# The causal mask moved from TensorE's matmuls to VectorE's additions, in a macaron layer of attention and routed experts

### What is the reference?

```python
def ffn(x, ...):
    q, k, v = heads(x @ w_qkv)                        # 16 heads of 8
    scores = einsum('bhqd,bhkd->bhqk', q, k) / sqrt(8)
    scores = where(causal, scores, finfo.min)
    o = merge(softmax(scores) @ v) @ w_o
    h = layernorm(x + o, g1, b1)
    probs = softmax(h @ wg); topv, topi = top_k(probs, 2)
    w = one_hot_weights(topv / topv.sum(-1), topi)
    h1 = gelu(einsum('bsd,edf->ebsf', h, w1) + bb1)
    y = einsum('ebsf,efd->ebsd', h1, w2) + bb2
    return layernorm(h + einsum('ebsd,bse->bsd', y, w), g2, b2)

x = x + 0.5 * ffn(layernorm(x), ...)
x = x + dilated_attention(layernorm(x))               # rate 4, segments of 64
x = x + 0.5 * ffn(layernorm(x), ...)
```

### What was edited?

The matmuls that add the mask are gone. VectorE adds `causal` to the two diagonal blocks while it moves them to an SBUF tile `masked`, takes the maximum of the unmasked block out of PSUM, and then gives the pair of banks free; when both pairs are through, it takes the maxima of the diagonal blocks from `masked`. SBUF for `masked` is found in other places: `h_rows` keeps 5 jobs, not 6; a few start-up tiles are merged or lie in the buffer `weights`, whose first load therefore waits until the zeros are written out.

```diff
-KEPT = 6
+KEPT = 5
...
-        part_max = sb("part_max", [P, 3, 4, GROUPS])
+        part_max, masked = sb("part_max", [P, 3, 4, GROUPS]), sb("masked", [P, 2, 2, 2, P])
...
+        bb1_rows, zeros = weights[0:E * FC, 0, 0:P], weights[:, 1, 0:D]
...
                 if (s, t) == (0, 0):
                     sp.wait_ge(packed_in, 16 * PACKED)
+                    sp.wait_ge(zeroed, 32)
...
                     for i in (2 * a, 2 * a + 1):
                         rows = slice(32 * i, 32 * i + SLOT)
-                        pe.matmul(ps_quad[:, i, S:3 * P], q4[rows, par, j, at:at + P], k4[rows, par, j, at:at + P],
-                                  start=False, stop=True, tile_position=(32 * i, 0), skip_group_check=True)
-                for a in range(2):
-                    for i in (2 * a, 2 * a + 1):
-                        mm = pe.matmul(ps_quad[:, i, P:3 * P], ident_bf[:, :],
-                                       causal[:, :].unsqueeze(1).broadcast_to([P, 2, P]), start=False, stop=True,
-                                       skip_group_check=True)
+                        mm = pe.matmul(ps_quad[:, i, S:3 * P], q4[rows, par, j, at:at + P],
+                                       k4[rows, par, j, at:at + P], start=False, stop=True,
+                                       tile_position=(32 * i, 0), skip_group_check=True)
                     mm.then_inc(pair_full[a], 1)
...
             def scores(n, j):
                 for a in range(2):
                     heads = slice(2 * a, 2 * a + 2)
                     pair_used(dve, ("scores", n, j), a)
-                    dve.tensor_reduce(part_max[:, :, heads, j].rearrange("p c i -> p i c"),
-                                      ps_quad[:, heads, 0:3 * P].rearrange("p i (c k) -> p i c k", c=3), AX.X, ALU.max
+                    if maxima_done[a]:
+                        dve.wait_ge(dve_done, maxima_done[a])
+                    dve.tensor_tensor(masked[:, a, :, :, :],
+                                      ps_quad[:, heads, P:3 * P].rearrange("p i (c k) -> p i c k", c=2),
+                                      causal[:, :].unsqueeze(1).unsqueeze(1).broadcast_to([P, 2, 2, P]), ALU.add)
+                    dve.tensor_reduce(part_max[:, 0, heads, j], ps_quad[:, heads, 0:P], AX.X, ALU.max
                                       ).then_inc(pair_free[a], 1)
+                for a in range(2):
+                    heads = slice(2 * a, 2 * a + 2)
+                    pair_emptied(dve, ("scores", n, j), a)
+                    step(dve.tensor_reduce(part_max[:, 1:3, heads, j].rearrange("p c i -> p i c"),
+                                           masked[:, a, :, :, :], AX.X, ALU.max))
+                    maxima_done[a] = count[0]
                 if j == GROUPS - 1:
                     if n:
                         full(dve, ("shift", n - 1))
-                    for a in range(2):
-                        pair_emptied(dve, ("scores", n, j), a)
+                    settle()
```

More of the change, by code:

```diff
@@ L158, in build @@
         wqkv, wo, wgate = sb("wqkv", [P, 3 * D]), sb("wo", [P, D]), sb("wgate", [P, E])
-        bb1_rows, bb1_t = sb("bb1_rows", [E * FC, P]), sb("bb1_t", [P, E * FC])
+        bb1_t = sb("bb1_t", [P, E * FC])
         g1_row, b1_row = sb("g1_row", [P, D]), sb("b1_row", [P, D])
-        g2_row, b2_row = sb("g2_row", [P, D]), sb("b2_row", [P, D])
         g2_half, b2_half = sb("g2_half", [P, D]), sb("b2_half", [P, D])
@@ L168, in build @@
         phase_of = sb("phase_of", [P, RATE])
-        zeros = sb("zeros", [P, D])
         xs = sb("xs", [P, CHUNKS * TT, D])
@@ L289, in _ @@
             sp.dma_start(wgate[:, :], wg).then_inc(small_in, 16)
-            sp.dma_start(bb1_rows[:, :], bb1.rearrange("e (c p) -> (e c) p", p=P)).then_inc(small_in, 16)
-            for row, given in ((g1_row, g1), (b1_row, b1), (g2_row, g2), (b2_row, b2)):
+            sp.dma_start(bb1_rows, bb1.rearrange("e (c p) -> (e c) p", p=P)).then_inc(small_in, 16)
+            for row, given in ((g1_row, g1), (b1_row, b1), (g2_half, g2), (b2_half, b2)):
                 sp.dma_start(row[:, :], given.rearrange("(a n) -> a n", a=1).broadcast_to([P, D])
@@ L309, in pack @@
                     sp.dma_start(sorted_h[i].rearrange("(t p) d -> p t d", p=P),
-                                 zeros[:, :].unsqueeze(1).broadcast_to([P, TILES, D])).then_inc(zeroed, 16)
+                                 zeros.unsqueeze(1).broadcast_to([P, TILES, D])).then_inc(zeroed, 16)
             def spread(m, which):
@@ L582, in _ @@
             pe.wait_ge(const_dve, CONSTANTS_DVE)
-            pe.transpose(ps_quad[:, 0, 0:E * FC], bb1_rows[:, :], ident[0:E * FC, 0:E * FC]).then_inc(bias_turned, 1)
+            pe.transpose(ps_quad[:, 0, 0:E * FC], bb1_rows, ident[0:E * FC, 0:E * FC]).then_inc(bias_turned, 1)
             pe.wait_ge(bias_ready, 1)
@@ L672, in _ @@
             sc.wait_ge(small_in, 16 * SMALL)
-            sc.activation(g2_half[:, :], g2_row[:, :], ACT.Copy, scale=0.5)
-            sc.activation(b2_half[:, :], b2_row[:, :], ACT.Copy, scale=0.5)
+            sc.activation(g2_half[:, :], g2_half[:, :], ACT.Copy, scale=0.5)
+            sc.activation(b2_half[:, :], b2_half[:, :], ACT.Copy, scale=0.5)
             sc.wait_ge(bias_turned, 1)
@@ L685, in _ @@
         def _(dve):
-            count = [0]
+            count, maxima_done = [0], [0, 0]
             def step(ins):
@@ L1051, in _ @@
             pool.memset(ones_bf[:, :], 1.0)
-            pool.memset(zeros[:, :], 0.0)
+            pool.memset(zeros, 0.0)
             pool.memset(power[:, :], -0.5)
```

### What did one profiled run look like?

How to read it: one execution, slowest core, us unless ns; L and a number is a source line. 1 busy time by engine, 2 the same in 40 slices (tenths; PEclk the granted TensorE clock), 3 DMA queues, 4 the chain that set the end, 5 groups by cost and what they waited for, 6 DMA issues and landing times. The chain is left out here.

```text
span 1224.4 us, 29447 instructions
## 1 busy us (share of the span) xinstructions
PE 1057.8 (86%) x11041; PEld 850.3 (69%) x11041; DVE 668.5 (55%) x2097; ACT 641.3 (52%) x1377; POOL 569.1 (46%) x708
## 2 busy tenths in 40 slices
PE   1689898899999999999999999999999998776560
PEld 0555566678777777878787777878787787776560
DVE  4445656555556773676556773677556754340413
ACT  1033333466666566666566656666566667453230
POOL 1022334513555536554654536464655556544315
PEclk9598888899999899999999899999999999898795
DMA  5077010636474635564464535564464755677651
GB/s 112 9 149 170 6 35 20 187 113 191 145 207 134 168 115 153 162 186 144 127 190 132 157 110 159 160 190 145 126 197 134 202 162 174 198 253 253 186 207 43
DMA packets 116467, 180.98 MB, mean 148 GB/s; under 512 B 12360, under 2 KB 79464, under 8 KB 116328
## 3 DMA queue, kind: packets, MB, share of 16 engines
q1 hardware_dynamic: 108136, 162.32, 46.0%
q0 software_dynamic: 8192, 16.79, 4.5%
HBM read 145.10 MB, written 38.68 MB: 150 GB/s over the span
## 5 line engine op out<-in xcount | busy, mean ns | idle before, releaser
L748 DVE TENSOR_REDUCE part_max<-ps_quad 128x6 f32<-128x768 f32 x256 | 233.0, 952 | 155.2 <-PE ps_quad L417 155.2
L618 ACT ACTIVATE probs<-ps_quad 128x768 f32<-128x768 f32 x256 | 196.3, 809 | 208.6 <-PE ps_quad L443 208.3
L654 ACT ACTIVATE act<-ps_ring,weights 128x128 f32<-128x128 f32 x736 | 204.8, 379 | 110.1 <-PE ps_ring L537 109.3
L972 POOL TENSOR_SCALAR_AFFINE_SELECT probs<-probs 128x512 f32<-128x512 f32 x256 | 161.8, 646 | 215.4 <-ACT probs L618 212.0
L537 PE MATMUL ps_ring<-tile_t,weights 128*128 128x128 f32 x1472 | 208.8, 289 | 24.8 <-DVE tile_y L877 16.3
L537 PEld LDWEIGHTS ps_ring<-tile_t,weights 128*128 128x128 f32 x1472 | 188.3, 201 | 42.3 <-issue 37.1
L546 PE MATMUL ps_ring<-weights,act 128*128 128x128 f32 x1472 | 201.0, 283 | 7.2 <-DVE tile_y L877 3.8
L546 PEld LDWEIGHTS ps_ring<-weights,act 128*128 128x128 f32 x1472 | 181.5, 195 | 23.8 <-issue 15.8
L977 POOL TENSOR_TENSOR rstd<-var_eps,power 128x4 f32<-128x4 f32 x56 | 57.9, 1034 | 266.6 <-DVE var_eps L704 266.6
L1030 POOL DMA_INDIRECT picked<-sorted_outputs,place x128 | 123.9, 968 | 76.1 <-issue 75.9
L1017 POOL DMA_INDIRECT sorted_rows<-h_rows,place x128 | 124.7, 974 | 51.1 <-issue 34.0
(11 more groups left out here) (130 smaller groups left out, 1354.5 us busy)
## 6 DMA issues: line engine op xcount, KB each, us to landing
weights<-expert_weights SPq DMA_DIRECT2D x184, 578.0 KB, 5.0
tile_rows<-sorted_rows SPq DMA_DIRECT2D x56, 192.0 KB, 5.3
sorted_outputs<-tile_y SPq DMA_DIRECT2D x56, 192.0 KB, 2.1
query_key_parts<-qk SPq DMA_DIRECT2D x32, 256.0 KB, 2.0
k<-query_key_parts SPq DMA_DIRECT2D x64, 64.0 KB
q<-query_key_parts SPq DMA_DIRECT2D x64, 64.0 KB
sorted_rows<-zeros SPq DMA_DIRECT2D x2, 1472.0 KB, 10.8
xs<-in_L_attn_x SPq DMA_DIRECT2D x8, 256.0 KB, 6.5
```

The costliest lines, as they stand in the source:

```text
L618: sc.activation(probs[:, r % PROBS, 2 * a:2 * a + 2, :], ps_quad[:, 2 * a:2 * a + 2, 0:3 * P], ACT.Exp, scale=HD ** -0.5).then_inc(pair_fr ...
L654: ins = sc.activation(act[:, k % ACTS, f, :], bank(use)[:, f * P:(f + 1) * P], ACT.Gelu_apprx_tanh, bias=weights[:, k % WEIGHTS, 2 * F + f ...
L748: dve.tensor_reduce(part_max[:, :, heads, j].rearrange("p c i -> p i c"), ps_quad[:, heads, 0:3 * P].rearrange("p i (c k) -> p i c k", c=3 ...
L972: pool.affine_select(out=both, in_=both, compare_op=ALU.is_ge, fill=0.0, base=0, pattern=[[0, 2], [0, 2], [1, P]], channel_multiplier=-1). ...
```

### How fast was the old version?

| | before |
|---|---|
| time, median of 3 runs | 1231.56 us (1230.25 to 1233.14) |
| the profiled execution | 1226.21 us, span 1224.4 us |
| TensorE (PE) busy | 1057.8 us, 86% |
| weight loads (PEld) | 850.3 us, 69% |
| VectorE (DVE) busy | 668.5 us, 55% |
| ScalarE (ACT) busy | 641.3 us, 52% |
| GpSimd (POOL) busy | 569.1 us, 46% |
| mean granted TensorE clock | 0.93 |

### Faster or slower?

The edit cost 1.1% of the run time.

| | before | after |
|---|---|---|
| time, median | 1232.99 us (10 runs) | 1245.46 us (10 runs) |
| ratio, 95% interval | | 1.0112 [1.0088, 1.0137] |
| span of the profiled execution | 1224.4 us | 1241.2 us |
| TensorE busy | 1057.8 us | 1034.4 us |
| VectorE busy | 668.5 us | 826.8 us |

The change makes the kernel slower by 1.1%. TensorE has 512 matmuls fewer and its busy time falls by only 23 us; ScalarE and GpSimd are unchanged within 1 us.

What follows compares the result with a forecast made beforehand. The prediction took TensorE to bound the kernel where the change acts. From 1231.6 us it took 57.6 for the mask matmuls and added 15 for VectorE's delays, giving 1189 us, with a range of 1168 to 1219 us.

Steps and rivals of the forecast that it cites:

- VectorE's delays: Deferred reduces, 1.4 us a piece, ahead of expert outputs and normalisations in VectorE's order: charged 15 us where normalisation and routing crowd.
- The mask matmuls' saving: Four mask matmuls removed in each of 128 scores pieces, 0.45 us a piece, 57.6 us.
- nearly all on the path: At the scores pieces, nearly all of the 57.6 us of removed mask matmuls was to shorten the run.
- four ring banks: Ring banks were to absorb most of the delay from the deferred reduces, except where normalisation and routing crowd together.
- Room on VectorE: At 12 scores pieces in 100 us, VectorE gains some 19 us on 64, about 87% of a shortened stretch.
- VectorE's durations: In a scores piece, per pair of heads: addition 683 ns, reduce of 256 about 400, reduce of 512 from SBUF about 680.
- The 205 us: VectorE's added work over all scores pieces, each going from 1.9 to about 3.5 us.
- The banks' hold: A pair of banks of scores is held about 1.1 us where it was 0.95; the first pair can begin earlier.
- The buffers: The smaller ring of kept rows and the zero buffer sharing memory with the weights should cost nothing.
- The rival in the prediction: VectorE bounds crowded halves; TensorE waits 0.6 us a piece for ring banks and shifts: about 1251 us; slower had chance 0.10.

Runs made afterwards that it cites:

- both masks: The changed kernel with the mask matmuls put back and VectorE's work as in the change: 1281.87 us, ratio to before 1.0422.
- VectorE made lighter: The kernel without any mask on the scores, with VectorE's reduce of 768 elements cut to the first 256: 1158.75 us, ratio to before 0.9425.

### Why was the prediction wrong?

The forecast was 1189 us, faster. The kernel took 1245.5 us, slower by 1.12% [0.88%, 1.37%]. The sum was 1231.6 - 57.6 for the mask matmuls + 15 for VectorE's delays. The main cause of the outcome: VectorE's additional work, done in order, costs 43 us (the changed kernel took 1245.5 us; with VectorE's old reduce put back and no mask at all, 1202.7 us), while the removed matmuls give only 30 us, because they save 0.35 us a piece and not 0.45, and because TensorE was not bound by its own work alone.

- **The mask matmuls' saving: 128 x 0.45 = 57.6 us, nearly all on the path.** Both parts failed. The next piece's first matmul does start 0.45 us sooner, but its second and all behind it only 0.35 us sooner (median of 98 pieces at full clock in both traces), as the eight matmuls behind the scores take 1.16 us where they took 1.06: 128 x 0.35 is about 45 us. And "nearly all on the path" failed. With the matmuls gone and nothing in their place the time went from 1232.8 us (the kernel before with the same buffers) to 1202.7 us, by 30 us. The trace of that run shows more idle time of TensorE than before (134.3 us against 113.7) and more of the other matmuls' time at half clock (127.1 against 96.9): TensorE arrived sooner at places where it waits for the others.
- **VectorE's delays: 15 us.** This is the term that turned the sign. It was 43 us without the mask matmuls, and 49 us with them (1281.9 us with both masks). The forecast counted on four ring banks to absorb the delay. The largest wait is not for them: an exps piece waits until VectorE has come to the scores ahead of it in the two pairs of banks, 28.1 us in all against 17.2, the longest 3.0 us against 1.9. With the waits of the shift's transposes and of experts' matmuls, VectorE ended 101.4 us of TensorE's waits, against 74.8.
- **Room on VectorE.** The forecast had VectorE at about 87% of a stretch and took that for enough room. VectorE was busy at 73 to 79%, and even so each us of its work cost about 0.3 us: with TensorE's work the same, VectorE at 550, 672, 712, 813 and 827 us of busy time gave 1159, 1203, 1217, 1238 and 1245 us. No level below which its work was free shows in this range, though at 550 us the banks also came free sooner than at 672.
- **VectorE's durations.** 684, 415 and 676 ns, forecast 683, about 400 and about 680. The 205 us worked out from them were too large: busy time rose by 158 us. An instruction can start some 80 ns before the recorded end of the one ahead of it (starts at 697.38 and 697.98 us for one of 0.68 us), which for 512 more instructions is about 40 us. An error to the safe side, which did not help.
- **The banks' hold.** About 1.1 us for 0.95, as forecast. It is not the main cause: with the old reduce ahead of the release, and the late reduces still behind it, the kernel took 1237.7 us.
- **The buffers.** Said to cost nothing, and so it is: 0.9997 [0.9969, 1.0025] for them alone.
- **The rival in the prediction** had VectorE as the bound in the crowded halves, with TensorE waiting 0.6 us a piece for ring banks and shifts, at 1251 us, and slower had a chance of 0.10. It came near the time, in part by luck. TensorE does wait for VectorE, at the shifts too, but idle time rose by 0.31 us a piece (40.2 / 128); another 0.32 us (41.5 / 128) is longer matmul time, much of it from the clock, which the rival did not have. Its chance was too small.
- **What the sum had no term for: TensorE's clock.** After minus before in the traces is -64.8 us for the mask matmuls, +40.2 us idle and +41.5 us for the same other matmuls, of which more ran at half clock (156.9 us against 96.9). Of these 41.5 us 11.5 are in the exps matmuls, where they include short waits for the second pair of banks. The granted clock falls after waits of TensorE for VectorE, in the busy middle 3 times before and 11 times after, each within about 1.1 us of the end of such a wait. One of them: busy 1.96 us of 5 from 695 to 700 us, then 5.00 us of 5 at a clock of 0.56, in which eight matmuls took 2.08 us, not 1.06. A stall thus costs more than its own length. The Trainium skill, "TensorE: Matmul & The Clock Gate", Part 1, describes two states, 1.2 and 2.4 GHz, where sustained activity releases the throttle; the trace agrees, with 2.08 and 1.06 us for eight such matmuls. How the 43 us split between waiting and the clock was not tested apart: no run held the clock and let the waits be.

### What carries over to other kernels?

A TensorE that is 93 to 96% busy is not the only bound where engines hand few banks to each other in order: what it gives up comes back only in part (30 of 58 us here), and what VectorE takes up is charged from the first us (about 0.3 us for each us, with VectorE busy for 56 to 67% of the span). A removed group of matmuls is to be priced at the second matmul behind it, not at the first (0.35 against 0.45 us here). Before moving work to an engine with idle time, look for waits on exactly that engine in the bottleneck's list (VectorE ended 74.8 of the 126 us already before the change), and price them in the chain, with the lower clock that longer stalls bring. Here about 60 us less work of TensorE was paid for with 158 us more of VectorE, a bad exchange at these prices; less work for VectorE in the scores gave 44 us for 122 us in a run without mask matmuls, and was not tried with them.

### What did the runs show of the hardware?

- A reduce out of SBUF was hardly faster than one out of PSUM. Two sizes out of PSUM, 415 ns for 256 elements and 952 for 768, give 1.05 ns an element, so 684 ns for 512; out of SBUF 512 took 676 ns. The Trainium skill, "VectorE: DVE Perf Modes", section "The perf-mode tier table", has tensor_reduce at its basic rate whether the operand is bf16 or fp32 in SBUF or lies in PSUM; the trace agrees for fp32 in both memories, with these three durations, and no run here has a bf16 operand.
- Removing matmuls can lower the mean granted clock: 0.929 to 0.948 over fifteen runs of the kernel before, 0.913 to 0.936 over four without any mask on the scores. With VectorE made lighter as well it was 0.931 to 0.943.
- Waits of TensorE of a few us are enough to be followed by the half clock: at 687.5 us of the trace of before it was granted 0.65 us after the end of one wait of 1.95 us, and the 14 falls between 250 and 1050 us in the traces of before and after each came close behind a wait for VectorE of 1.1 to 3.1 us.
- Waits can hide in matmul time. The lighter VectorE was worth 45 us from TensorE's first matmul to its last with the recorded idle time unchanged (134.3 and 134.5 us); 35.8 us of them came out of the recorded time of the exps matmuls, whose ends overlap the next starts.
